# DLRM tower: pairs with the last four gathered features apart in the last tile, the first ids spread by products with ones, rows turned later among the tables

## What was changed

- The pairs are laid out anew. The 23 features without the last bank (12 gathered, 10 looked up, the dense one) form 253 pairs; the last bank's four features with the 23 others and among themselves form the rest, with nine places, three of them of weight zero. `z` is packed in two copies per tile and turned in three pieces of 115, 115 and 105.
- In the last tile `products` takes the 23 features alone. Once the last bank is there, `late_products` multiplies all 27 features with its four, and `last_transpose` and `last_pairs(2, ...)` carry those pairs on. The six transposes that kept TensorE busy near the end are gone.
- The order on TensorE: banks 3 to 5 are turned one table later, banks 6 and 7 behind all tables; products of tiles 2 and 3 run in one piece instead of between parts of layer 1.
- The ids of the first two tables come as single rows and are spread over the partitions by products with ones, copied out by ScalarE; before, each came by a DMA of 256 KB. The first table's loads are issued sooner, the compacted ids of the others are made later. One-hots are built in pairs of chunks nearly everywhere; ScalarE builds one pair for each table from the second on.

```diff
@@ -8,13 +8,17 @@
 SLOT = 32
 T = 4
 NT = T * 128
-SH = NF // 2
-ROWS = NF + SH
-ZF = 9
-ZT = NF // ZF
-ZP = ZF * SH
+QB = 4
+FE = NF - QB
+SH = FE // 2
+ROW_L = FE + SH
+ROW_Z = ROW_L + QB
+ROWS = ROW_Z + 2
+ZK = (5 * FE, 5 * FE, FE + QB * FE + 9)
+ZS = (0, ZK[0], ZK[0] + ZK[1])
+ZT = len(ZK)
...
-SLOTS = GATHERED + PICKED + [F]
+FIRST = NGA - QB
+SLOTS = GATHERED[:FIRST] + PICKED + [F] + GATHERED[FIRST:]
 CH = [-(-TABLE_ROWS[f] // P) for f in PICKED]
 MAXCH = max(CH)
-ACT_CHUNKS = ((), (0, 1), (4, 5, 6, 7)) + tuple((ch - 2, ch - 1) for ch in CH[3:])
...
-DIRECT = 2
+SPREAD = 2
+IDS_BUF = 6
 SPLITS = 3
 RING = 14
 LO_PARTS = 3
@@ -39,17 +44,17 @@
 
 NB = NGA // QB
 
-AFTER_TABLE = {1: (0,), 3: (1,), 4: (2,), 5: (3,), 6: (4,), 7: (5,), 8: (6,), 9: (7,)}
-
-TURNS = [("rows", i) for i in range(10)] + [("pairs", 0), ("rows", 10), ("rows", 11), ("pairs", 1),
-         ("rows", 12), ("rows", 13), ("pairs", 2), ("rows", 14), ("rows", 15), ("pairs", 3)]
+AFTER_TABLE = {1: (0,), 3: (1,), 4: (2,), 6: (3,), 7: (4,), 8: (5,)}
+
+TURNS = [("rows", i) for i in range(9)] + [("pairs", 0), ("rows", 9), ("pairs", 1), ("rows", 10), ("rows", 11),
+         ("rows", 12), ("pairs", 2), ("rows", 13), ("rows", 14), ("pairs", 3), ("rows", 15), ("last", 3)]
 
 
 def groups():
...
+        def scored(t):
+
+            return L[:, 1, 0:H2] if t < T - 1 else flat((T - 1) % 2)[:, 0:H2]
+
+        def from_rows(t, a, dims):
+
+            full = G[:, t % 2, :, :]
+            return bass.AP(full.tensor, full.offset + a, [list(full.ap[0])] + dims)
+
+        def z_part(t, a, b, n):
+
+            return z[:, t % 2, a:b].rearrange("p (s i) -> p s i", i=n)
 
...
 
-            load_ids(sp, 0)
             half = CH[0] // 2
             first = tables[PICKED[0]].rearrange("(p c) d -> p c d", p=P)
             sp.dma_start(raw[:, 0, 0:half, :], first[:, 0:half, :]).then_inc(s_raw[0], 16)
             sp.dma_start(raw[:, 0, half:CH[0], :], first[:, half:CH[0], :]).then_inc(s_half, 16)
+            sp.dma_start(dist[0:NP, 0, :].bitcast(i32), ids_picked.rearrange("j t p -> j (t p)")).then_inc(s_some, 16)
             load_table(sp, 1)
-            load_ids(sp, 1)
             sp.wait_ge(s_less, 2)
-            sp.dma_start(ids2, idq[0:NP, BUF - 1, :, :]).then_inc(s_ids2, 16)
+            sp.dma_start(ids2, idq[0:NP, IDS_BUF - 1, :, :]).then_inc(s_ids2, 16)
             load_table(sp, 2)
             sp.wait_ge(s_ids2, 16)
             load_ids(sp, 2)
             load_table(sp, 3)
             load_ids(sp, 3)
+            load_ids(sp, 4)
             next_table(BUF)
-            load_ids(sp, 4)
+            load_ids(sp, 5)
             next_table(BUF + 1)
-            load_ids(sp, 5)
             for j in range(BUF + 2, NP):
                 next_table(j)
                 next_ids(j)
             sp.dma_start(xT[:, :, :], x_t).then_inc(s_x, 16)
             sp.wait_ge(s_used, used(8))
             sp.dma_start(h1T[:, :, :, :].rearrange("k a c p -> k a (c p)"), w_dense.rearrange("a k n -> k a n")).then_inc(s_wd, 16)
-            sp.dma_start(wp[0:ZP, :, :], w_pairs.rearrange("i k n -> k i n")).then_inc(s_wp, 16)
-            sp.dma_start(wp[ZP:ZP + 1, ZT - 1, :], b1.rearrange("(a n) -> a n", a=1)).then_inc(s_wp, 16)
+            sp.dma_start(wp[0:ZK[0], 0:2, :], w_pairs[0:ZS[2], :].rearrange("(i k) n -> k i n", i=2)).then_inc(s_wp, 16)
+            sp.dma_start(wp[0:ZK[2], 2, :], w_pairs[ZS[2]:ZN, :]).then_inc(s_wp, 16)
+            sp.dma_start(wp[ZK[2]:ZK[2] + 1, 2, :], b1.rearrange("(a n) -> a n", a=1)).then_inc(s_wp, 16)
             sp.dma_start(w2s[:, :, :], w2.rearrange("(c k) n -> k c n", k=P)).then_inc(s_w2, 16)
             sp.dma_start(b2s[:, :], b2.rearrange("(a n) -> a n", a=1).to_broadcast([P, H2])).then_inc(s_bw, 16)
...
+            def last_late():
+
+                t = T - 1
+                act.wait_ge(s_g, 3 * T)
+                copy(z_part(t, ZN - 9, ZN, 3), from_rows(t, SLOT * (ROW_L + 1) + FE, [[SLOT, 3], [SLOT + 1, 3]])).then_inc(s_zl, 1)
+                act.wait_ge(s_z, ZT * T)
+                copy(zT[0:ZK[2], t % 2, 2, :], TP[turn("last", t) % 2][0:ZK[2], 0, :]).then_inc(s_zc, 1)
 
...
+            def spread(j):
+
+                act.wait_ge(s_wide, j + 2)
+                copy(idq[:, j, 0, :], spread_bank(j + 1)).then_inc(s_spread, 1)
+                nc.scalar.activation(idq[:, j, 1, :], spread_bank(j + 1), ACT.Copy, bias=-1.0).then_inc(s_spread, 1)
 
             def one_hot(j):
...
+            act.dma_start(row_int(0), ids_picked[0:1, :, :].rearrange("a t p -> a (t p)")).then_inc(s_row, 16)
+            act.dma_start(row_int(1), ids_picked[1:2, :, :].rearrange("a t p -> a (t p)")).then_inc(s_row, 16)
+            spread(0)
             split_hi(0)
+            spread(1)
             split_hi(1)
             one_hot(1)
             for j in range(NP):
@@ -414,23 +471,25 @@
                     if j - 1 in [js[-1] for js in GROUPS]:
                         picked(group_of(j - 1))
             picked(len(GROUPS) - 1)
+            features(6)
+            picked_late()
             features(7)
-            picked_late()
             features(8)
-            features(9)
             pairs(0)
             relu1(0)
+            features(9)
+            pairs(1)
+            relu1(1)
             features(10)
             features(11)
-            pairs(1)
-            relu1(1)
             features(12)
+            pairs(2)
+            relu1(2)
             features(13)
-            pairs(2)
             features(14)
-            relu1(2)
+            pairs(3)
             features(15)
-            pairs(3)
+            last_late()
             relu1(3)
 
         @block.vector
...
 
-                def circular(i, ready):
-                    dve.wait_ge(s_g, 4 * t + ready)
-                    full = G[:, t % 2, :, :]
-                    copy(z[:, t % 2, ZF * i:ZF * (i + 1), :],
-                         bass.AP(full.tensor, full.offset + (SLOT + 1) * ZF * i + SLOT,
-                                 [list(full.ap[0]), [SLOT + 1, ZF], [SLOT, SH]])).then_inc(s_zp, 1)
-
-                turned(1, 22)
-                turned(22, NF)
-                if t >= 2:
-                    dve.wait_ge(s_z, ZT * (t - 1))
-                circular(0, 1)
-                turned(NF, 31)
-                turned(31, ROWS)
-                circular(1, 3)
-                circular(2, 4)
+                if not late:
+                    if t >= 2:
+                        dve.wait_ge(s_zp, 3 * (t - 1))
+                    turned(1, FE, 1)
+                    turned(FE, ROW_L, 0)
+                    if t >= 2:
+                        dve.wait_ge(s_z, ZT * (t - 1))
+                    dve.wait_ge(s_g, 3 * t + 2)
+                    copy(z_part(t, 0, SH * FE, FE), from_rows(t, SLOT, [[SLOT, SH], [SLOT + 1, FE]])).then_inc(s_zp, 1)
+                else:
+                    turned(ROW_L, ROW_Z, FE)
+                    dve.wait_ge(s_g, 3 * t + 3)
+                    copy(z_part(t, SH * FE, ZN - 9, FE), G[:, t % 2, ROW_L:ROW_Z, 0:FE]).then_inc(s_zp, 1)
+                    if t < T - 1:
+                        copy(z_part(t, ZN - 9, ZN, 3),
+                             from_rows(t, SLOT * (ROW_L + 1) + FE, [[SLOT, 3], [SLOT + 1, 3]])).then_inc(s_zp, 1)
 
             def score(t):
 
@@ -474,11 +530,11 @@
...
+            def first_hots():
+
+                dve.wait_ge(s_wide, 1)
+                for c in begins(0):
+                    if c == 2:
+                        ids_less_one()
+                        dve.wait_ge(s_spread, 2)
+                    w = width(0, c)
+                    row = spread_bank(0) if w == 1 else row_ids(0)[0]
...
+            copy(ones_row(), one[:, :]).then_inc(s_one, 1)
             dve.wait_ge(s_key, len(set(CH)))
             copy(key[:, :, :], keyi[:, :, :]).then_inc(s_key, 1)
+            for j in range(SPREAD):
+                dve.wait_ge(s_row, 32)
+                copy(row_float(j), row_int(j)).then_inc(s_float, 1)
             dve.wait_ge(s_key, len(set(CH)) + 1)
-            one_hot(0)
+            first_hots()
             for k in range(LO_PARTS):
                 split_lo(0, k)
             split_lo(1, 0)
...
             def products(t, m):
 
+                whole = t < T - 1
                 if m == 0:
-                    pe.wait_ge(s_et, NB * (t + 1))
+                    pe.wait_ge(s_et, NB * (t + 1) - (not whole))
                     pe.wait_ge(s_pc, len(GROUPS) + (0, 1, 2, 2)[t])
                     if t == 0:
                         pe.wait_ge(s_xe, 1)
                     if t >= 2:
-                        pe.wait_ge(s_g, 4 * (t - 1))
+                        pe.wait_ge(s_g, 3 * (t - 1))
+                n = NF if whole else FE
                 for r in range(8 * m, 8 * m + 8):
                     for q in range(P // SLOT):
-                        e = ET[:, P * t + SLOT * q + r, 0:NF]
```

(186 more changed lines are left out.)

119 lines of the change are left out of this document (57 added, 62 removed).

## The computation

```python
e = jnp.stack([tbl_0[ids[:, 0]], ..., tbl_25[ids[:, 25]]], axis=1)        # 512 x 26 x 128
sd = einsum('bfd,bd->bf', e, dense)
ss = einsum('bfd,bgd->bfg', e, e)
z = concatenate([dense, sd, ss[:, iu, ju]], axis=1)                        # iu, ju: pairs i < j
h = concatenate([z, dense], axis=1)
h = maximum(h @ W_top1 + b_top1, 0)
h = maximum(h @ W_top2 + b_top2, 0)
y = h @ W_top3
```

## Baseline

| what | before |
|---|---|
| time, median of 3 | 111.59 us |
| the profiled execution | 110.72 us, its span 108.8 us |
| TensorE matmul busy | 92.7 us (85%) |
| TensorE weight load busy | 77.7 us (71%) |
| VectorE busy | 53.0 us (49%) |
| ScalarE busy | 54.1 us (50%) |
| GpSimd busy | 69.6 us (64%) |
| granted TensorE clock | full in all 40 slices |
| chain that ended last | GpSimd 58%, issue 18%, TensorE 15%, DMA 5% |

### Its profile

The page is one execution under the profiler, slowest core; times in us unless marked ns, Lnnn a source line. Parts: engine busy times, 40 slices in busy tenths (PEclk is TensorE's granted clock), DMA queues, the critical chain, the costliest instruction groups (busy, mean ns, idle before and its releaser), DMA issues.

```text
span 108.8 us, 3410 instructions
## 1 busy us (share of the span) xinstructions
PE 92.7 (85%) x1486; PEld 77.7 (71%) x1486; DVE 53.0 (49%) x115; ACT 54.1 (50%) x71; POOL 69.6 (64%) x72
## 2 busy tenths in 40 slices
PE   4959898699999999974998649997999896969891
PEld 4946586388788888844986539886888786847790
DVE  3389999395997997990000710064004700035201
ACT  4048939999999999996302330015004322200330
POOL 3878787788777777777677777677777773000000
PEclk9999999999999999999999999999999999999999
DMA  1698699879889412899212222211221211000000
GB/s 32 197 367 316 186 415 384 301 140 315 313 246 331 139 48 63 197 342 351 71 48 54 72 53 56 54 48 48 62 68 51 54 48 48 0 6 6 0 6 1
DMA packets 7013, 15.07 MB, mean 138 GB/s; under 512 B 1762, under 2 KB 2530, under 8 KB 6998
## 3 DMA queue, kind: packets, MB, share of 16 engines
q1 hardware_dynamic: 4950, 10.65, 28.8%
q0 software_dynamic: 2048, 4.20, 14.3%
HBM read 14.82 MB, written 0.02 MB: 136 GB/s over the span
## 4 chain that ended last, share of the span: by engine, by line
POOL 58%; issue 18%; PE 15%; DMA 5%; POOLq 1%; ACT 1%; DVE 0%; ACTq 0%; DVEq 0%
POOL rows L297 58%; PE L L700 4%; DMA rows<-in_tbl,idx 3%; PE GP L626 2%; PE L L655 2%; PE GP L685 2%; DMA idx<-in_ids 2%; POOLq L69 1%; PE TP L611 1%; PE L L685 1%; PE TP L716 1%; PE GP L669 1%; PE L L650 1%; PE L L710 1%; ACT h1T L337 1%
## 5 line engine op out<-in xcount | busy, mean ns | idle before, releaser
L297 POOL DMA_INDIRECT rows<-in_tbl,idx x64 | 68.7, 1074 | 20.5 <-issue 18.9
L450 DVE STREAM_TRANSPOSE G<-GP 128x672 f32<-128x672 f32 (+3 forms) x16 | 7.1, 484 | 30.0 <-PE GP L626 30.0
L560 PE MATMUL GP<-hot,hi 128*128 128x512 f32 x50 | 19.2, 406 | 1.7 <-ACT hi L305 1.1
L512 DVE TENSOR_SCALAR hot<-idq,key 128x1024 fp32r<-128x1024 int16 x26 | 20.1, 784 | 0.0
L564 PE MATMUL GP<-hot,lo 128*128 128x512 f32 x50 | 18.6, 394 | 0.0
L494 DVE TENSOR_TENSOR lo<-raw,hi 128x384 fp32r<-128x384 f32 (+2 forms) x30 | 15.6, 529 | 4.4 <-ACT hi L305 4.3
L305 ACT ACTIVATE ET<-TP 128x512 f32<-128x512 f32 x16 | 9.3, 589 | 12.8 <-PE TP L611 12.8
L305 ACT ACTIVATE hi<-raw 128x1024 fp32r<-128x1024 f32 (+2 forms) x11 | 11.4, 1036 | 7.2 <-DMA raw<-in_tbl 7.2
L560 PE MATMUL L<-hot,hi 128*128 128x512 f32 (+1 forms) x36 | 13.0, 373 | 1.4 <-ACT hot L398 1.4
L626 PE MATMUL GP<-ET 128*27 128x27 f32 x1024 | 12.2, 192 | 1.7 <-issue 1.6
L611 PE MATMUL TP<-ident,rows 128*128 128x128 f32 x64 | 9.7, 277 | 4.4 <-DMA rows<-in_tbl,idx 4.4
(11 more groups left out here) (55 smaller groups left out, 94.5 us busy)
## 6 DMA issues: line engine op xcount, KB each, us to landing
raw<-in_tbl SPq DMA_DIRECT2D x6, 512.0 KB, 6.1
idq<-ids SPq DMA_DIRECT2D x8, 256.0 KB, 5.2
raw<-in_tbl SPq DMA_DIRECT2D x3, 640.0 KB, 6.1
rows<-in_tbl,idx POOLq DMA_INDIRECT x64, 4.5
wp<-in_w_pairs SPq DMA_DIRECT2D x1, 702.0 KB
idp<-in_ids_picked SPq DMA_DIRECT2D x2, 256.0 KB, 5.1
raw<-in_tbl SPq DMA_DIRECT2D x2, 256.0 KB, 4.7
h1T<-in_w_dense SPq DMA_DIRECT2D x1, 512.0 KB, 4.0
```

The source lines that it names most:

```text
L297: pool.indirect_dma_start(out=rows[:, t % ROW_TILES, k, :], out_offset=None, in_=tables[f], in_offset=bass.IndirectOffsetOnAxis(ap=idx[:, ...
L450: nc.vector.transpose(G[:, t % 2, a:b, :], by_pair[:, g:g + b - a, :]).then_inc(s_g, 1)
L512: nc.vector.tensor_scalar(hot[:, q % RING:q % RING + w, :].rearrange("k s n -> k (s n)"), row, key[:, kind(j), c:c + 1], None, ALU.is_equa ...
L560: nc.tensor.matmul(bank_of(j)[:, 0:n], hi[:, b, c, :], hot[:, (used(j) + c) % RING, 0:n], start=c == 0, stop=False)
```

## On the chip

The edit cost 18.2% of the run time.

| | before | after |
|---|---|---|
| time, median | 111.55 us (110.89 to 112.11) | 132.13 us (131.25 to 138.22) |
| ratio | | 1.182, 95% interval 1.171 to 1.194 |
| the profiled execution | 110.72 us, span 108.8 us | 132.67 us, span 130.9 us |
| TensorE matmul busy | 92.7 us | 104.4 us |
| TensorE idle (span less busy) | 16.1 us | 26.5 us |

A forecast was written before the change was run, and what follows sets the result against it. Tables bound the first half through their products, and TensorE stays the limit to the end, where the last products are followed by their own chain: 111.6 - 4.2 + 0.7 + 4.0 = 112.1 us, range 109.0 to 114.3.

The forecast's parts named there:

- The start: First half, among the tables: bank wait 2.3 us gone, about 1 of one-hot waits, first table a little under 1 sooner; -4.2 us.
- The middle: Products of tiles 2 and 3 no longer laced with layer 1: open eviction and swap against vanishing waits, net +0.7 us.
- two copy waits of 0.8: In the middle, after tile 2's products: two more waits of some 0.8 us for a 0.60 us feature copy.
- The end: From the last products to the last layer 2 product: 7.6 us before, 11.6 after with swap and late products, so +4.0.
- The stated way to the other side: Late products' pace follows columns, 4 instead of 27: they shrink under 1 us, swap waits overlap turned banks, giving 109.6 us.

## Afterwards

### Why the prediction was wrong

Forecast were 112.1 us and, by stages, -4.2 at the start, +0.7 in the middle and +4.0 at the end. Measured were 132.13 us, and in the spans +3.4, +8.4 and +10.3. The step that failed is the price of the products on TensorE in the middle and at the end: they were taken at the rate of one short piece, with the waits for instructions in long runs and the half clock behind them at nothing. Slower had the largest of the three chances, 0.46, but for a swap left uncovered, which is a small part of what happened.

The main cause of the slower time is the new order of the work on TensorE: the products of whole tiles in unbroken runs, and a second such run because the last tile's products are taken in two passes. With the start as before, putting that order back, with one pass for the last tile, took 127.87 to 115.73 us, and the stretch behind tile 0's products from 67.3 to 54.9 us: 12.4 of the 18.7 us that it had grown by (67.2 less 48.5). Two parts of it, each put back alone in the changed kernel, gave 5.7 us each in that stretch: tile 2's products laced with layer 1 again, and the last tile in one pass; two traces with nothing altered in that stretch differ by 3.0 us there. The remaining 6.4 us are with the new layout of pairs, whose last swap (VectorE bringing the products to one sample per partition) stands uncovered (a wait of 1.96 us, half clock behind it), the banks turned later, and the six transposes that had kept TensorE busy near the end; these three were not told apart. The new start is a second cause: put alone into the kernel before, it gave 120.67 us (115.99 to 121.68) beside 110.03, and with the old start the changed kernel took 127.87 us for 132.13.

- **The start, -4.2 us.** The step said that the wait for one bank of gathered rows and those for one-hots vanish, and that the first table begins sooner. By an estimate it came: 63.7 us less the 6.66 us wait and some 1.7 us of half clock behind it leave 55.3, about 5 us sooner than the 60.3 before. No run shows it, as no kernel with the new start was without a held gather. What failed is the silent assumption that the gathers stay as they were. With the new start a gather among the first five is held for 5.3 to 11.8 us in each of six kernels; with the old start none of four has one over 2.79 us. Which of the loads does it stays open: with the ids of tables 4 and 5 loaded in their old place it was held for 5.43 us, within the scatter. TensorE's first bank of rows hangs on that gather.
- **The middle, +0.7 us, measured +8.4.** The step priced the uncovered swap (2.45 us less a bank: forecast some 1.9, measured 1.68) and two copy waits of 0.8 (measured 0.81 and 0.69) rightly, and set 2.8 us of vanishing waits against them, of which 2.1 for banks did vanish. It left out the holes (1.13, 1.55 and 2.59 us, for one of 1.06 before) and the clock (layer 1 of tile 2 in 6.7 us at half clock, 4.3 at full). With tile 2's products laced again the hole, the wait and the half clock there went together.
- **The end, +4.0 us, measured +10.3.** Forecast were 11.6 us in five terms. Forecast against measured: swap 2.1 and 2.25; transposes, copy and first pairs 1.9 and 2.4; late products, the second pass of the last tile, 2.6 and 4.7; second pairs, bias, transpose and copy 2.1 and 3.1; last pairs and layer 2 2.9 and 5.25. The order of the steps was right and the sizes were not. The rate of 256 products in 2.6 us was taken from a piece of 95, with the hole of 1.06 us ahead of it left out; 154 late products went in 1.45 us, then came a hole of 2.29. From 121.3 us on the same work runs at half clock, which is most of what the last two terms lack. The 7.6 us that the step reads for the stretch before are 7.53 by its rows (106.52 less 98.99); that moves nothing.
- **The stated way to the other side** was that a product of 4 columns is quicker than one of 27. It is not: 154 of 4 columns in 1.45 us and 178 of 23 columns in 1.67 us are both 9.4 ns each, and 128 of 27 columns in 1.27 us, in the kernel before, 9.9 ns. So splitting off four features saved next to nothing of the first pass and cost a second whole one. It also hid no wait: the last bank's gathers were issued by 96.0 us, and TensorE came to that stage at 113.6.

What the holes are: waits for instructions. Between the hole in tile 2's products and the one in tile 3's lie 506 matmuls and weight loads (40 + 8 + 6 + 64 + 8 + 16 + 8 + 356 by the timeline), between that and the one in the late products 508 (156 + 16 + 4 + 8 + 16 + 308). Counted from the start of the trace, the hole in tile 3's products stands behind 2691 to 2693 of TensorE's instructions in all ten kernels, whatever was changed in them. So the holes stand at a fixed count, and not at an operand or a buffer. The fetches can be seen too. Behind 98 us no gather and no load of a table runs any more, and the last two columns in these stretches of the changed kernel, DMA share and GB/s, show what is left:

```profile
107.00:108.00 1.00, 0.34 (x40) 0.23 (x28) 0.00 (x0) 0.00 (x0) 0.00 (x0) 1.00 0.09 16
108.00:109.00 1.00, 0.00 (x0) 0.00 (x0) 0.00 (x0) 0.00 (x0) 0.00 (x0) 1.00 0.00 0
109.00:110.00 1.00, 0.07 (x8) 0.07 (x12) 0.00 (x0) 0.00 (x0) 0.00 (x0) 1.00 0.00 0
...
116.00:117.00 1.00, 0.88 (x104) 0.79 (x95) 0.00 (x0) 0.00 (x0) 0.00 (x0) 1.00 0.08 16
117.00:118.00 1.00, 0.00 (x0) 0.00 (x0) 0.00 (x0) 0.00 (x0) 0.00 (x0) 1.00 0.00 0
```

Each of the two is one packet of 16 KB on the queue of kind "instruction". The trace has the first from 107.00 to 108.44 us; TensorE ran dry at 107.34 and went on at 109.93, 1.49 us behind the landing. The second is there from 116.53 to 117.78; TensorE ran dry at 116.88 and went on at 119.17, 1.39 us behind. It is so everywhere: the ten traces have 36 holes of over 0.3 us that are put down to "issue", all of them in products, and each ends 1.22 to 1.57 us behind the landing of such a packet. No two packets start less than 3.42 us apart, while 128 products of 9.4 ns, with their weight loads 256 instructions, go in 1.2 us; by that a hole in a long run is about 2.2 us (an estimate), and 2.29 and 2.59 were measured.

The profile counts 14 such packets of 0.23 MB in all, 16 KB each, for the 3458 matmuls and weight loads. The Trainium skill, "Runtime: NRT & Kernel Launch", section "Instruction fetch mechanics", says that instructions come in blocks of 16 KiB, 256 of them, by a DMA queue that the sequencer drives. By that the trace agrees: 506 and 508 are two blocks less a few instructions that the trace does not list. The same section says that fetching is hidden because issuing is slower. Here the measurement decides: it is not hidden behind products, as the landings show; 60 slower transposes set between the products filled 4.4 us of the holes, and the same products in one piece, in the kernel before, opened a hole of 1.45 us and widened one of 1.06 to 2.04 with no instruction added, 114.97 us for 110.93.

The clock: it fell behind stretches with TensorE busy 0.45 and 0.49 us of 2, and 0.07 of 2, and with the holes filled by transposes it stayed full from 66 us to the end. The Trainium skill, "TensorE: Matmul & The Clock Gate", section "Part 1: The HAM clock gate (the "warmup" mystery)", describes two levels, 1.2 and 2.4 GHz, and that an idle TensorE is given the lower one. The trace agrees: 0.50 and 1.00 granted.

### What to carry to other kernels

Very small matmuls in long unbroken runs use up instructions faster than they arrive. Lace them with wide matmuls that are needed anyway: they cover the supply of instructions, the wait for the engine behind, and the clock, all three at once. A rate read from a short piece of such a run must not be multiplied up, least of all from a row with an unexplained idle time ahead of it. When early loads are moved, look at the gathers that are in flight beside them: here one gather was held for 8 us, and the wait behind it cost more than all waits that the move was to remove.

### What was not expected of the hardware

- Holes of 1.5 to 2.6 us in runs of tiny products, 506 and 508 instructions apart, each ending 1.22 to 1.57 us behind the landing of a 16 KB packet of instructions.
- A product of 4 moving columns issues no faster than one of 23: 9.4 ns each.
- One indirect DMA of the first five held for 5.3 to 11.8 us under the new start, with the DMA engines' share at 0.3 to 1.2 in the microseconds meanwhile; with the old one, at similar shares, 2.79 us at most.
- The clock halves three times late in a kernel whose TensorE is busy 80% of its span.
